# Attention and a routed feed-forward layer on one core: a rolled loop whose keys and queries go through memory, rewritten as an unrolled pipeline that keeps them on the chip

## The diff under test

The kernel is rewritten; nearly every line differs. What it does:

- The host hands over `x`, the mask and the keys in the layout of the chip: padded pairs, the 56 used keys already transposed (`ctx_t`), and the small constants in three packed arrays. Memsets that cleared padding, the transposes of keys and the making of constants on the chip go.
- `stacks_d`, the six bf16 combinations and their transfers go. Queries and keys stay float32 in SBUF. ScalarE writes the keys four times (`head_keys`), each time with the rows of one head in four kept and the rest zero, so that a product with a contraction of 32 rows gives the scores of four heads at 57 columns each.
- Scores of all 16 heads of a pair go to two banks at once; VectorE takes maximum and difference of 912 columns in one instruction each. The next pair's scores wait for that difference.
- All turns are written out (`for g in range(1, GROUPS + 3)`); two PSUM banks serve as a ring for the transposes and projections, two others for the small products, each use waiting for the one two before.
- The router's choice is by the two greatest logits; the weights come from one exponential of their difference (ScalarE) and five small steps on GpSimd (`weigh`); a record has 138 numbers and is written once per group and scattered four times. The count of earlier tokens moves to GpSimd, ahead of that group's scatters.
- PE multiplies constants (`keep_warm`, 512 columns each) at the start, in turns 8 to 10 and before the experts: 11, 42 and 42 products.
- An expert has 2 tiles of 128 slots and 32 further slots; the 32 of four experts are stacked on the 128 partitions and multiplied together (`rest`).
- The load of the first choices runs ahead of the last expert's scatter, the four pieces of the second choices go through two queues, and the stores are whole rows of the padded layout.

```diff
-                        sp.dma_start(to[:], stacks_d[g + 1, which].rearrange("s (d h) t -> (s d) h t", h=H))\
-                        sp.dma_start(to[0, :, 2 * a:2 * a + 2, :], parts[:, 0, a:a + 1, :].broadcast_to([D, 2, GT]))\
...
-                    mm(score_b[p][i][:], ident_b[:], rows, start=True, stop=False, skip_group_check=True)
-                    for h in range(8):
-                        for j in range(2):
...
+            def scores(n):
...
+                wait(pe, sub_d, n)
+                lay_bias(n, 0, slice(0, 2 * SH))
+                lay_bias(n, 1, slice(0, SH))
+                if n % GP == 0:
+                    pe.wait_ge(ring_ev, filled("qk" if t else "q", t))
+                for half, width in ((0, PAD), (1, PAD // 2)):
+                    if half:
+                        lay_bias(n, 1, slice(SH, 2 * SH))
+                    heads = slice(SH * half, SH * (half + 1))
+                    for rows in range(0, 2 * PAD, width):
...
+                        for i in range(2):
+                            lanes = slice(SLAB * (2 * i + half), SLAB * (2 * i + half + 1))
+                            last = mm(score_heads(i)[rows:rows + width, heads, :], queries[t % 2][lanes, asked],
+                                      head_keys[t % 2][lanes, :, first:first + KEYS], start=False, stop=True,
+                                      skip_group_check=True)
...
+            for g in range(1, GROUPS + 3):
...
+                    norm(g + 2)
+                mix(GP * (g - 2) + 1)
+                scores(GP * g)
...
+                    keep_warm(WARM_TURN[g - GROUPS])
...
+                    turn_moe(g - 3)
...
+                    values(g)
+                transpose_probs(4 * (g - 1) + 2)
...
+                    gate(g - 3)
...
+                    turn_y(g - 2)
+                transpose_probs(4 * (g - 1) + 3)
...
+                    project(g + 2)
...
+                    output(g - 2)
+                scores(GP * g + 1)
...
+                    ranks(g - 3)
+                mix(GP * (g - 1))
+                transpose_probs(4 * g)
+                transpose_probs(4 * g + 1)
...
+                for hp in range(HP):
+                    for j in range(2):
+                        last = mm(to[PAD * j:PAD * (j + 1), VW * hp:VW * (hp + 1)],
...
+                    weigh(g - 3)
...
+                    power2(g - 2)
...
+                    count(g - 3)
...
+                    scatter(g - 3)
...
+                for h in range(SH):
+                    last = sc.activation(head_keys[t % 2][:, h, :].rearrange("p (b k) -> p b k", k=PAD)[:, :, 0:S],
...
+                                         ACT.Identity, bias=bk_head[:, h:h + 1], scale=head_of[:, h:h + 1])
...
+            def rest(k, experts):
+                for f in range(FC):
+                    for c, e in enumerate(experts):
+                        last = mm(down_rest(k)[REST * c:REST * (c + 1), :], hid[e % HIDS][:, f, 128 * FULL:SLOTS],
+                                  w2_s[:, e, f, :], start=(f == 0), stop=(f == FC - 1), skip_group_check=True)
```

More of the change, by code:

```diff
@@ new lines, in count, with scatter @@
+            def count(t):
+                pool.wait_ge(post_d, posted("rank", t))
+                for p in range(GP):
+                    pool.wait_ge(earlier_d, GP * t + p + 1)
+                    gp.tensor_tensor(earlier[:], earlier[:], taken[:, p, :], add).then_inc(earlier_d, 1)
+            def scatter(t):
+                pool.wait_ge(xn2_d, GP * (t + 1))
+                pool.wait_ge(lower_d, t + 1)
+                pool.wait_ge(token_d, t + 1)
+                pool.wait_ge(weigh_d, t + 1)
+                pool.wait_ge(slot_d, t + 1)
+                hold(pool, passed["pool"])
+                if t == 0:
+                    pool.wait_ge(slots_cleared, 16)
+                for p in range(GP):
@@ new lines, in project, with values @@
+            def project(t):
+                pe.wait_ge(ring_ev, filled("norm", t))
+                to = take_ring("qk", t)
+                project_queries(to)
+                project_keys(to, t, GT).then_inc(ring_d, 1)
+            def values(t):
+                if t == 0:
+                    pe.wait_ge(wvo_in, 16)
+                pe.wait_ge(meanT_ev, 1 if t < 2 else 2)
+                to = take_ring("v", t)
+                for p in range(GP):
+                    n = GP * t + p
+                    last = mm(to[:, D * p:D * (p + 1)], ctxT[:, 2 * n:2 * n + 2].rearrange("c j k -> c (j k)"),
+                              wvo_s[:, 0:D], start=True, stop=True)
+                last.then_inc(ring_d, 1)
@@ new lines, in mix @@
+            def mix(n):
+                if not 0 <= n < PAIRS:
+                    return
+                t, p = n // GP, n % GP
+                pe.wait_ge(probT_ev, 2 * n + 2)
+                pe.wait_ge(ring_ev, filled("v", t))
+                to = take_post("mix", n)
+                for hp in range(HP):
+                    for j in range(2):
+                        last = mm(to[PAD * j:PAD * (j + 1), VW * hp:VW * (hp + 1)],
+                                  probsT[p][:, hp, PAD * j:PAD * (j + 1)], vals[t % 2][:, GP * p + j, hp, :],
+                                  start=True, stop=True, skip_group_check=True)
+                last.then_inc(post_d, 1)
@@ new lines, in turn_y, with turn_moe, output @@
+            def turn_y(t):
+                pe.wait_ge(post_read, posted("mix", GP * t + 1))
+                transposes(take_ring("y", t), y).then_inc(ring_d, 1)
+            def turn_moe(t):
+                pe.wait_ge(xn2_d, GP * (t + 1))
+                transposes(take_ring("moe", t), rec[t % RECS]).then_inc(ring_d, 1)
+            def output(t):
+                pe.wait_ge(ring_ev, filled("y", t))
+                to = take_post("wo", t)
+                for p in range(GP):
+                    last = mm(to[:, 128 * p:128 * (p + 1)], yT[:, 128 * p:128 * (p + 1)], wvo_s[:, D:2 * D],
+                              start=True, stop=True)
+                last.then_inc(post_d, 1)
```

1543 lines of the change are left out of this document (790 added, 753 removed).

## The computation

```python
# x: 32 x 56 x 128, ctx: 32 x 1500 x 128, 16 heads of 8 features
x = x + attention(k=ctx, q=layernorm(x), v=ctx, causal mask and mask)   # @ Wo + bo
x = x + moe(layernorm(x))
# moe: logits = xf @ gate_w + gate_b; softmax; the two best of 8 experts per token, their weights normalised
# rank = cumsum of the choices over the 1792 tokens; an expert takes its first 280 tokens (slots)
# h = relu(xin @ w1[e] + b1[e]); out = (h @ w2[e] + b2[e]) * weight; scattered back and added
```

## Baseline

| | us |
|---|---|
| median of 3 runs | 261.83 (254.03 to 264.32) |
| the profiled execution's own time | 255.97 |
| its span, first to last instruction | 254.3 |
| start, to the first scores | 32.9 |
| turn 0 | 14.5 |
| turns 1 to 7 | 122.4 |
| drain, to the first expert's rows | 22.7 |
| experts | 42.3 |
| end | 19.5 |

### One profiled run, no edit

The page is one execution under the profiler, slowest core; times in us unless marked ns, Lnnn a source line. Parts: engine busy times, 40 slices in busy tenths (PEclk is TensorE's granted clock), DMA queues, the critical chain, the costliest instruction groups (busy, mean ns, idle before and its releaser), DMA issues.

```text
span 254.3 us, 5097 instructions
## 1 busy us (share of the span) xinstructions
PE 171.6 (67%) x1706; PEld 140.2 (55%) x1706; DVE 122.8 (48%) x491; ACT 101.8 (40%) x233; POOL 97.7 (38%) x115
## 2 busy tenths in 40 slices
PE   0402689988998989999889029883006999999000
PEld 0201448876786857868589017872004899898000
DVE  5166053575758878495752008243500344544134
ACT  2422526776596955877462103532101322331000
POOL 5733310515157373665616001413450066466400
PEclk9999999998599986999757555555555899999855
DMA  2914747175783636747599656000008001101076
GB/s 58 161 30 125 143 126 142 34 185 147 236 146 105 152 51 169 124 129 139 114 382 294 182 124 272 7 7 0 12 10 190 1 28 34 30 23 41 24 258 217
DMA packets 31224, 29.56 MB, mean 116 GB/s; under 512 B 5529, under 2 KB 26346, under 8 KB 30180
## 3 DMA queue, kind: packets, MB, share of 16 engines
q1 hardware_dynamic: 29412, 27.11, 42.1%
q0 software_dynamic: 1792, 2.20, 3.5%
HBM read 16.59 MB, written 13.81 MB: 120 GB/s over the span
## 4 chain that ended last, share of the span: by engine, by line
PE 37%; DMA 25%; SPq 15%; issue 7%; POOL 6%; ACT 4%; DVE 3%; POOLq 1%; ACTq 0%; DVEq 0%
DMA k<-stacks_d 13%; PE bank L1045 8%; PE bank L1035 7%; SPq L309 7%; PE bank L923 5%; PE bank L911 4%; DMA stacks_d<-parts 4%; PE bank L901 3%; PE bank L897 3%; DMA xs<-x_in 3%; DMA chosen<-choice_d 3%; POOL parts L422 2%; SPq L311 2%; PE bank L953 2%; POOL slots_d L396 2%
## 5 line engine op out<-in xcount | busy, mean ns | idle before, releaser
L396 POOL DMA_INDIRECT slots_d<-rec,slot_i x32 | 31.9, 996 | 24.4 <-issue 8.7
L923 PEld LDWEIGHTS bank<-vals,probsT 128*64 128x64 f32 x512 | 31.8, 154 | 5.3 <-ACT probsT L471 2.8
L923 PE MATMUL bank<-vals,probsT 128*64 128x18 f32 x512 | 33.4, 224 | 1.4 <-ACT probsT L471 1.4
L446 POOL DMA_INDIRECT choice_d<-ow,dst_i x24 | 22.0, 918 | 29.3 <-DVE ow L868 24.4
L660 DVE TENSOR_REDUCE row_max<-bank 128x8 f32<-128x456 f32 x32 | 19.9, 623 | 23.6 <-PE bank L901 23.2
L897 PE MATMUL bank<-bias,ident_b 128*128 128x512 bf16 (+1 forms) x32 | 16.1, 503 | 16.5 <-DMA k<-stacks_d 16.5
L911 PE MATMUL bank<-ident,probs 128*128 128x128 f32 x128 | 23.8, 334 | 1.2 <-ACT probs L466 1.1
L403 POOL TENSOR_TENSOR rs<-ve,minus_half 128x2 f32<-128x2 f32 x8 | 5.7, 713 | 46.8 <-DVE ve L635 41.9
L1045 PE MATMUL bank<-w_s,hid 128*96 128x128 f32 x192 | 22.4, 274 | 0.0
L1045 PEld LDWEIGHTS bank<-w_s,hid 128*96 128x96 f32 x192 | 21.5, 164 | 0.1
L471 ACT ACTIVATE probsT<-bank 128x512 f32<-128x512 f32 x32 | 17.9, 601 | 9.0 <-PE bank L911 9.0
(11 more groups left out here) (129 smaller groups left out, 303.3 us busy)
## 6 DMA issues: line engine op xcount, KB each, us to landing
stacks_d<-parts SPq DMA_DIRECT2D x40, 128.0 KB
q<-stacks_d SPq DMA_DIRECT2D x8, 384.0 KB, 4.9
k<-stacks_d SPq DMA_DIRECT2D x8, 384.0 KB, 6.6
w_s<-w_in SPq DMA_DIRECT2D x1, 2048.0 KB, 10.2
choice_d<-zeros SPq DMA_DIRECT2D x1, 2048.0 KB, 6.7
chosen<-choice_d SPq DMA_DIRECT2D x4, 512.0 KB, 5.7
slots_d<-zeros SPq DMA_DIRECT2D x1, 1170.0 KB, 4.5
xg<-slots_d SPq DMA_DIRECT2D x8, 146.2 KB, 3.8
```

What stands on the lines that cost most here:

```text
L396: gp.indirect_dma_start(out=slots_d, out_offset=bass.IndirectOffsetOnAxis(ap=slot_i[:, k, p:p + 1], axis=0), in_=rec[:, k, p, :], in_offse ...
L446: gp.indirect_dma_start(out=choice_d, out_offset=bass.IndirectOffsetOnAxis(ap=dst_i[i][:, t:t + 1], axis=0), in_=ow[i][:, t, :], in_offset ...
L923: last = mm(av_p[PAD * j:PAD * (j + 1), VW * hp:VW * (hp + 1)], probsT[p][:, hp, PAD * j:PAD * (j + 1)], vals[:, GP * p + j, hp, :], start ...
```

## Expected

PE was taken to set the turns. Start 26.5, turns 1 to 7 96.5, drain 32.6, experts 38.4 and end 12.3 gave 206.3, with 1.67 around the span 208 us; 182 to 242 for 8 in 10.

## On the chip

The changed kernel takes 191.89 us (median of six runs, 189.58 to 195.04), the kernel before 259.2 beside it. The forecast was 208 us, with 182 to 242 for 8 in 10.

A forecast was written before the change was run, and what follows sets the result against it.

The forecast's parts named there:

- the likeliest case: Whole kernel: narrow products overlap two at a time; 208 us, own range 196 to 222, chance 0.53.
- The start: From the beginning to the second group's scores: 26.5 us, bounds 24.1 and 29.5, where before it took 47.4.
- The value mix: Per pair on PE, halves alternating: 17 of 32 steps of 57 ns, with a change 1.1 us, bound 1.83.
- The rest of PE's turn: PE's transposes, projections, values, output, logits and count products in each turn: 5.5 us.
- N products cost N+1 steps: Scores in a turn: each float32 product's second half overlaps only the next one's first half; 3.49 us a pair.
- the first rival: Scores: all narrow products of a set run together, 1.58 us a pair, 186 us in all; chance 0.25.
- my list of small steps: Drain, from turn 8 on: last probabilities to count, until group 6's slots are there; 15.4 us, bounds 12 to 18.
- One of the signs of being wrong: Before the experts: constant products still running when the rows have landed would show the forecast wrong.
- warmed, that goes: First expert: its first up ran at the lower clock before, 4.18 us for 1.94; constant products would remove that.
- PE sets that turn: Kernel before, a middle turn, 107.9 to 121.3: PE, busy 12.81 of 13.40 us at clock 1.00, sets its length.
- turns 6 and 7 together are 21.7 us longer: Kernel before: these turns take 29.70 and 18.80 us, together 21.7 longer than two of 13.4.
- The rival on the other side: Turns: the clock stays at 0.50 throughout, 9.2 us more a turn, 272 us in all; chance 0.05.

The follow-up runs named there:

- a_rows: Changed kernel with both banks of scores taking queries and keys from the same 32 rows, two products sharing one array part: 214.80 us, ratio 0.846 to the kernel before.
- a_runs: Changed kernel with the value mix's eight products of one half ahead of the other half's eight, instead of alternating: 219.06 us, ratio 0.858 to the kernel before.
- a_weigh: Changed kernel with the last two groups' weights worked out on VectorE right after the choice, instead of on GpSimd: 188.04 us, ratio 0.732 to the kernel before.
- a_cold: Changed kernel with all 95 constant products left out: 193.00 us, ratio 0.759 to the kernel before.
- a_same: The changed kernel again without any edit, the measure for its variants: 192.83 us, ratio 0.759 to the kernel before.
- b_wmix: Kernel before, with expert weights' loads moved behind the last read of the stacks and the value mix alternating halves: 242.34 us, ratio 0.951 to the kernel before.
- a_bias1: Changed kernel with the bias of both banks laid at once, ahead of the score products: 190.86 us, ratio 0.749 to the kernel before.

## Afterwards

### Why the prediction was right, and where it was not

**Right.** The sign, and the time within the range. That the time came so near is luck in part: the turns were 24 us under the forecast and the later stages 10 over it, and 191.89 lies outside the likeliest case's own 196 to 222. The start, 26.8 for 26.5, is luck in part as well: the second pair's scores ran at clock 0.50 there and took 2.9 us (16.93 to 19.84), where 3.5 had been counted at the upper clock, because their products overlap more than was forecast. The value mix: 1.05 for 1.1; with two halves the forecast's 17 steps and the 16 of a fuller overlap lie too close to tell the two apart. The rest of PE's turn: 10.64 less 3.37 for two pairs' scores and 2.09 for two mixes is 5.18, for 5.5. PE sets the new turn: `a_rows` and `a_runs` lengthened the kernel by no less than PE's work. The expert's pitch at the upper clock: 3.95 for 3.94 (146.29, 150.24, 154.18). That GpSimd's scatters and what stands between them set the drain's end (`a_weigh`, and `a_cold`, in which PE's clock made no difference there).

**The step that failed** is the one from which the score term came: "the second half of each can overlap only with the first half of the next: N products cost N+1 steps". It gave 3.49 for a pair; 1.70 was measured. Fourteen pairs of turns 1 to 7 by 1.8 make 25 us, the whole of the 24 by which the turns came out under the forecast. The rows of before showed neighbours on two halves; from these I made a rule on order within the queue which no row bore out. `a_rows` shows the rule that holds: a set takes as long as the part with most products, and by `a_runs` only where neighbours in the queue change parts often enough. That was the first rival, at 186 us with a chance of 0.25. The Trainium skill, "TensorE: Matmul & The Clock Gate", Part 3 (Packing small matmuls — row/col tiling), which gives packed small products the duration of one plus some 4 ns for each further one, agrees with the 0.55 of both sets.

**Terms that were too small**, 10 us in all. The drain to the landing took 32.6 for 30.15 (32.6 less the rows' 2.45): my list of small steps was 2.4 short, and the terms as I listed them add up to 31.7 and not to 32.6 (15.4, 5.2, 2.4, 5.1, 2.15 less an issue of 0.97, and 2.45). Between the landing and the first product I had 2.45 for the rows and 2.2 for the copies; the rests' loads, for which I had no term, made it 7.5 (132.1 to 139.64; 6.85 in `a_same`). One of the signs of being wrong that I had named is there, too: constants were still running when the rows had landed. From the landing to the transposes of the rows it is 3.25 us (132.09 to 135.34), 3.64 in `a_same`, but 2.31 in `a_cold`, which has no constants. It cost the path nothing, since the first products waited for the rests until 138.44. The first expert's clock: "warmed, that goes" did not come true. Its first four products took about 2 us instead of 1 with and without constants, and the step to the second expert 6.65 (5.71 in `a_same`, 5.55 in `a_cold`) instead of 3.95. The stacked rests gave a part of that back: three sets, of 32, 24 and 8 instructions with 8 on the fullest part in each, took 1.08, 1.07 and 1.06, 3.2 for 4.7, by the same rule as the scores. In the end the last scatter landed 6.05 after the last product (177.26 to 183.31) for 3.2: 1.65 is the landing beside the first choices' load, whose price I had from a row in which nothing else moved, and most of the rest is GpSimd's queue of four scatters, 1.27 each. The first sum came 3.9 after the loads' issue (183.38 to 187.31) for 3.3.

**A reading of before that was wrong without harm.** "PE sets that turn" rested on 12.81 busy us of 13.40. That stretch is not a period: from one turn's first bias to the next it is 14.6 us there (107.86 to 122.45), and it ends with a wait for k:

```profile
122.45 0.39 PE L897 MATMUL bank<-bias,ident_b 128*128 128x512 bf16 x1 [1.14 <-DMA k<-stacks_d]
```

`b_wmix` took 0.7 a pair off PE's work, and the turn that ran at 1.00 in both kernels did not get shorter. The sum did not use that reading, since the new turn was built up from its own instructions. Likewise "turns 6 and 7 together are 21.7 us longer" was right as a sum, but the queue was 11.2 of it; the low clock of turn 7 stayed when the queue's stall was gone. Nor did long waits for k come ahead of every fall of the clock: in turn 6 it fell between 123 and 124, with PE busy again, after the wait of 1.14 above. So the rewrite's other 56 us of the 67 did not come from that stall.

**The rival on the other side**, the clock at 0.50 in the turns, did not come here beyond turn 1 (a mean of 0.76 from 26.8 to 38.2), but `a_runs` and `a_rows` show that it was a real one: with as many instructions in another order, or on fewer parts of the array, the clock falls in the middle of turns. Why it fell there, and in turn 7 of the kernel before, stays open: in `b_wmix` the queue's stall and the mix in runs were both gone, and turn 7 stood at 0.50 all the same.

### What to carry to other kernels

For narrow products on parts of the array, count the products on the fullest part, and order the queue so that neighbours lie on different parts. A busy share near one is no proof that an engine sets the period: take the period between two equal instructions, and make that engine's work smaller or larger to see whether the period follows. Where a transfer's price is taken from a quiet row, ask what else will be under way in the new place.

### What was not expected of the hardware

- The clock fell to 0.50 with PE busy for all of the 4.00 us up to 58 (`a_runs`), when the 32 narrow instructions of a mix ran half by half; with the mix alternating, in the same place, it stayed at 1.00 (`a_same`). It fell in `a_rows` as well, where the mix alternates.
- A profile's clock column can be wrong at the start: in `a_cold` the stretch to 26.8 reads 1.00, but a bias of 228 columns there (18.59) took 0.37 us, as in stretches at 0.50, and 0.27 later (28.52).
- The change between two narrow sizes cost nothing that shows: 24 instructions in two sizes take 1.09 us in `a_bias1`, twice the 0.55 of each, while the full product between them in the changed kernel took 0.20 and only lengthens the 0.40 ahead of it by 0.10 when it is laid there.
